# The late units of a routed block: low halves on VectorE, stores of y rows on ScalarE's queue

### What does this kernel compute?

```python
x = x + tanh(g_xattn[0]) * xattn0(layernorm(x), ctx)      # tanh attention over the text
x = x + tanh(g_ffn[0])   * lora_linear(layernorm(x))
x = x + tanh(g_xattn[1]) * xattn1(layernorm(x), ctx)      # 16 heads
x = x + tanh(g_ffn[1])   * moe(layernorm(x))

def moe(x, ...):                                          # per 512 tokens, D = 256
    topk_idx, tw = route(x)                               # 4 of 16 experts per token
    h = einsum("td,edf->etf", x, gate_w)                  # F = 256
    u = einsum("td,edf->etf", x, up_w)
    y = einsum("etf,efd->etd", silu(h) * u, down_w)
    return (combine weights * y).sum(experts) + shared(x) # shared: 2 more experts' width
```

### Which lines change?

From the first late unit on, VectorE instead of GpSimd makes the low half, under a semaphore of its own (`glo_late`), which TensorE's down products and ScalarE's silu wait for. In VectorE's order it stands ahead of the next unit's product. The stores of the late units' y rows are issued by ScalarE one slot after it has copied them, and count on four semaphores of their own.

```diff
+FIRST_LATE = min(v.n for v in UNITS if v.at >= LATE)
...
+        def low_wait(eng, n):
+
+            if n < FIRST_LATE:
+                eng.wait_ge(glo_done, n + 1)
+            else:
+                eng.wait_ge(glo_late, n - FIRST_LATE + 1)
...
                 v = began(T, STORE)
-                if v and v.routed:
-                    if v.late:
-                        sp.wait_ge(y_kept, v.kept)
-                    else:
-                        sp.wait_ge(y_used, v.y_used[0])
-                    rows = y_dram[v.g][v.pair * 2 * P:(v.pair + 1) * 2 * P, :].rearrange("(b p) d -> p b d", p=P)
-                    sp.dma_start(rows, y_rows(v).rearrange("p (b d) -> p b d", b=2)).then_inc(y_stored[v.n % 4], 16)
+                if v and v.routed and not v.late:
+                    sp.wait_ge(y_used, v.y_used[0])
+                    store_rows(sp, v)
...
                 v = began(T, LOW)
-                if v:
+                if v and v.n < FIRST_LATE:
                     n = v.n % 4
                     pool.wait_ge(ghi_done, v.n + 1)
                     pool.tensor_tensor(hid_lo[:, n], tile[:, v.n % 2], hid_hi[:, n], ALU.subtract).then_inc(glo_done, 1)
...
                 if b == 0:
-                    pe.wait_ge(glo_done, v.n + 1)
+                    low_wait(pe, v.n)
...
                     if v.n >= 2:
-                        act.wait_ge(glo_done, v.n - 1)
+                        low_wait(act, v.n - 2)
...
+                v = began(T, STORE)
+                if v and v.late:
+                    act.wait_ge(y_kept, v.kept)
+                    store_rows(act, v)
...
                     if before:
-                        act.wait_ge(y_stored[v.n % 4], before[-1].stored)
+                        act.wait_ge(y_stored[4 + v.n % 4], before[-1].stored)
...
+                v = began(T, LOW)
+                if v and v.n >= FIRST_LATE:
+                    n = v.n % 4
+                    dve.wait_ge(ghi_done, v.n + 1)
+                    dve.tensor_tensor(hid_lo[:, n], tile[:, v.n % 2], hid_hi[:, n], ALU.subtract).then_inc(glo_late, 1)
```

More of the change, by code:

```diff
@@ L149, in plan @@
     entries = y_ps = y_used = y_kept = bank = 0
-    stored = [0] * 4
+    stored = [0] * 8
     freed = []
@@ L176, in plan @@
         if v.routed:
-            stored[n % 4] += 16
-            v.stored = stored[n % 4]
+            stored[4 * v.late + n % 4] += 16
+            v.stored = stored[4 * v.late + n % 4]
     assert nxt == [NPAIR] * GROUPS
@@ L207, in group_stored @@
 def group_stored(g):
-    return [max(v.stored for v in UNITS if v.routed and v.g <= g and v.n % 4 == n) for n in range(4)]
+    return [max([v.stored for v in UNITS if v.routed and v.g <= g and 4 * v.late + v.n % 4 == n], default=0) for n in range(8)]
 def tanh_slots(st):
@@ L374, in build, with store_rows @@
         y_late = [tanh_tiles[:, HRING - 1, n] for n in range(4)]
+        def store_rows(eng, v):
+            rows = y_dram[v.g][v.pair * 2 * P:(v.pair + 1) * 2 * P, :].rearrange("(b p) d -> p b d", p=P)
+            eng.dma_start(rows, y_rows(v).rearrange("p (b d) -> p b d", b=2)).then_inc(y_stored[4 * v.late + v.n % 4], 16)
         def y_rows(v):
@@ L406, in build @@
         xg_loaded = [sem(f"xg_loaded{n}") for n in range(XGRING)]
-        y_stored = [sem(f"y_stored{n}") for n in range(4)]
+        y_stored = [sem(f"y_stored{n}") for n in range(8)]
         place_chain, add_chain = sem("place_chain"), sem("add_chain")
@@ L445, in build @@
             sem(n) for n in ("gate_ps", "up_ps", "silu_done", "g_done", "ghi_done", "glo_done"))
+        glo_late = sem("glo_late")
+        def low_wait(eng, n):
[3 more added lines that the diff above has]
+                eng.wait_ge(glo_late, n - FIRST_LATE + 1)
         y_ps, y_used, y_kept = sem("y_ps"), sem("y_used"), sem("y_kept")
@@ L761, in slot @@
                         for m, count in enumerate(group_stored(g)):
-                            pool.wait_ge(y_stored[m], count)
+                            if count:
+                                pool.wait_ge(y_stored[m], count)
                         if g == 0:
```

### Where does the old version spend its time?

The page is one execution under the profiler, slowest core; times in us unless marked ns, Lnnn a source line. Parts: engine busy times, 40 slices in busy tenths (PEclk is TensorE's granted clock), DMA queues, the critical chain, the costliest instruction groups (busy, mean ns, idle before and its releaser), DMA issues.

```text
span 1577.6 us, 34593 instructions
## 1 busy us (share of the span) xinstructions
PE 1293.9 (82%) x11876; PEld 759.5 (48%) x11876; DVE 957.3 (61%) x2315; ACT 1082.7 (69%) x1781; POOL 592.6 (38%) x557
## 2 busy tenths in 40 slices
PE   4766686887589999997999899979997897688960
PEld 2211241343236554655556455645565676467750
DVE  7895648436954675379646885697458867012323
ACT  3999886967688899877789788876993352222320
POOL 2100121031473221415733445337425553735626
PEclk9777996898799999999999999999999999899995
DMA  6763502301134343344434554444337646459974
GB/s 180 237 204 101 120 1 80 94 20 42 47 97 98 102 128 107 82 113 111 156 91 120 144 168 116 140 110 153 99 112 162 195 121 152 160 141 233 274 204 120
DMA packets 228148, 202.55 MB, mean 128 GB/s; under 512 B 117099, under 2 KB 185875, under 8 KB 227987
## 3 DMA queue, kind: packets, MB, share of 16 engines
q1 hardware_dynamic: 215699, 166.78, 39.1%
q0 software_dynamic: 12288, 33.57, 7.0%
HBM read 107.49 MB, written 67.63 MB: 111 GB/s over the span
## 4 chain that ended last, share of the span: by engine, by line
PE 41%; DVE 24%; ACT 17%; POOL 9%; issue 7%; DMA 2%; POOLq 0%; DVEq 0%; SPq 0%; ACTq 0%
ACT tanh_tiles L1177 14%; PE psF L949 7%; PE psE L796 5%; PE psE L798 4%; PE psE L797 4%; POOL xs_rows L755 3%; PE psY L796 2%; PE psY L798 2%; PE psY L797 2%; DVE xn L1374 2%; DVE stats L1348 2%; PE psF L796 2%; DVE xc L1518 2%; PE psF L1116 2%; PE psF L802 1%
## 5 line engine op out<-in xcount | busy, mean ns | idle before, releaser
L1177 ACT ACTIVATE tanh_tiles<-feat,text_bias 128x512 f32<-128x512 f32 x1232 | 774.6, 713 | 74.5 <-DVE feat L1542 65.4
L949 PE MATMUL psF<-tanh_tiles,wslide 128*32 128x512 f32 x2464 | 374.8, 667 | 58.4 <-ACT tanh_tiles L1177 58.0
L734 POOL TENSOR_TENSOR hid<-tile,hid 128x512 f16<-128x512 f32 x128 | 149.1, 1166 | 369.5 <-ACT hid L1196 368.7
L1566 DVE TENSOR_TENSOR tile<-tile,psE 128x512 f32<-128x512 f32 x128 | 87.5, 684 | 174.8 <-ACT tile L1204 105.3
L782 POOL TENSOR_TENSOR work<-work 128x512 f16<-128x512 f32 (+1 forms) x80 | 94.9, 1189 | 211.4 <-DVE work L1701 211.4
L1196 ACT CAST hid<-tile 128x512 f16<-128x512 f32 x128 | 78.5, 614 | 136.0 <-DVE tile L1566 135.6
L796 PE MATMUL psY<-down,hid 128*128 128x256 f16 x512 | 143.2, 280 | 30.1 <-POOL hid L734 19.0
L755 POOL DMA_INDIRECT xs_rows<-xs,slot_i x128 | 128.5, 1004 | 84.5 <-issue 74.6
L796 PE MATMUL psE<-xg,gate_hi 128*128 128x128 f16 x768 | 143.0, 221 | 13.8 <-DVE tile L1566 7.6
L949 PEld LDWEIGHTS psF<-tanh_tiles,wslide 128*32 128x32 f32 x2464 | 54.2, 113 | 198.7 <-ACT tanh_tiles L1177 150.3
L796 PE MATMUL psE<-xg,up_hi 128*128 128x128 f16 x768 | 146.9, 221 | 1.6 <-ACT tile L1204 1.3
(11 more groups left out here) (301 smaller groups left out, 2846.4 us busy)
## 6 DMA issues: line engine op xcount, KB each, us to landing
down<-down_split SPq DMA_DIRECT2D x208, 256.0 KB
y_rows<-hid SPq DMA_DIRECT2D x54, 256.0 KB
xs_rows<-peakT SPq DMA_DIRECT2D x24, 512.0 KB, 6.3
y_rows<-tanh_tiles SPq DMA_DIRECT2D x42, 256.0 KB
down_split<-hid SPq DMA_DIRECT2D x18, 256.0 KB, 3.1
xscan<-in_x SPq DMA_DIRECT2D x8, 512.0 KB, 5.2
x<-in_x SPq DMA_DIRECT2D x8, 512.0 KB, 4.7
w_lin<-w_split SPq DMA_DIRECT2D x15, 256.0 KB
```

The lines of the kernel that those rows point to most:

```text
L734: pool.tensor_tensor(hid_lo[:, n], tile[:, v.n % 2], hid_hi[:, n], ALU.subtract).then_inc(glo_done, 1)
L949: last = pe.matmul(psF[32 * j:32 * j + 32, RHO, :], wslide[:, c, 31 - g:63 - g], tanh_tiles[:, st.at(SETS, 2 * g + c) % HRING, j], start=g ...
L1177: act.activation(tanh_tiles[:, n % HRING, j], feat[:, c], ACT.Tanh, bias=text_bias[:, c, col:col + 1]).then_inc(h_ready, 1)
L1566: dve.tensor_tensor(tile[:, n], tile[:, n], psE[:, (2 * v.n + 1) % 3], ALU.mult).then_inc(g_done, 1)
```

### How fast was the old version?

| | |
|---|---|
| measured, median of 3 | 1581.48 us |
| the profiled execution | 1579.39 us, span 1577.6 us |
| TensorE matmul busy | 1293.9 us (82%) |
| VectorE busy | 957.3 us (61%) |
| ScalarE busy | 1082.7 us (69%) |
| GpSimd busy | 592.6 us (38%) |
| low half, GpSimd, L734 | 128 times, mean 1166 ns |
| product, VectorE, L1566, same shapes but for the output | 128 times, mean 684 ns |
| TensorE's down products waiting for the low half, 1330 to 1530 us | 17.3 us in 6 waits, longest 4.6 us |

### What was predicted before the run?

The last group's scatters, which its first loads wait for, and VectorE's chain in the eighth step were taken as limits. 1581.5 - 6.3 + 4.5 = 1579.7 us; predicted 1579.5 us, 8 times in 10 between 1571 and 1586.

### Did it help?

About level: a run takes 0.26% less time than it did.

The changed kernel takes 1574.94 us (median of 14 runs) against 1578.85 us for the kernel before on the same chips: a ratio of 0.9974, 95% interval 0.9962 to 0.9987, about 4 us less. The profiled execution took 1577.03 us, its span 1575.3 us.

The account below looks back on a forecast made before the run.

Parts of the forecast that it names:

- what limits the move-up: Last group's start: first gather load waits for the scatters, down weights queue behind it; what follows moves up only 6.3 us.
- 17 - 6.3 = 11 us: Before the last group: of TensorE's 17.3 us waiting for low halves, all beyond 6.3 us becomes waiting for down weights.
- 6.3 us from the scatters: Last group's 32 scatters on GpSimd: without five low halves they take 40.3 us instead of 46.6, ending 6.3 us sooner.
- 4 to 5 us lost on VectorE's chain in the eighth step: Eighth step: VectorE gets 16 low halves, 11 us; 4 to 5 us land on the chain to the last routing.
- moving the stores gives little: Late units' stores, 0.4 us each on SyncE: SyncE has room, so moving them gives little; ScalarE has room for them.
- the last units lose at most a microsecond: Last units: TensorE already busy 47 of 50 us, nothing gained; low halves behind VectorE's gather waits may cost a microsecond.
- The strongest counter-case of the prediction: Eighth step and last group's start: no chain loss, no low-clock restart; about 10 us faster, 1571 us; over 0.5% faster: 0.2.

### Why was the prediction right, and which of its steps were not?

**The main cause.** The forecast was 1579.5 us and a small gain, 1.8 us; the kernel took 1574.94 us against 1578.85, 3.9 us less. The cause is the low halves (`hid_lo = tile - hid_hi`, 1.16 us each on GpSimd): five of them stood among the last group's 32 scatters, which GpSimd issues too and for which that group's first loads wait. With all late low halves on VectorE and the stores left on SyncE the kernel took 0.9967 of the time before (0.9950 to 0.9983), 5.2 us less; with the stores moved alone it took 1.0017 (0.9999 to 1.0035). With only the five low halves among the scatters moved it took 0.9980 (0.9960 to 0.9999), 3.2 us less. With each of these five made twice on GpSimd the scatters took 5.2 us more and the kernel 4.9 us more (1.0031, 1.0015 to 1.0048). So the kernel loses about the time by which GpSimd's other work lengthens the scatters, and by the ratios these five low halves give most of the gain; how much the other 45 add is not shown.

**Right: what limits the move-up.** The prediction said that the units (the blocks of rows that pass through the experts) ahead of the last group move up by more than the scatters, and that this isn't kept, because the last group's first load waits for the last scatter and the down weights queue behind it. TensorE in fact ran ahead and then waited 20.1 us for those weights, and the group's first load followed the last scatter by 1.48 us as before. The wait was longer than the 17 - 6.3 = 11 us or so that the prediction gave it.

**Mis-sized: 6.3 us from the scatters.** The prediction let 32 scatters follow each other every 1.27 us once the low halves are gone, 40.3 us instead of 46.6. The stretch shrank to 43.7 us, by 2.9 us. Two things explain it. First, there is a hole ahead of the 29th scatter: scatters 28 and 29 start 3.26 us apart in the changed kernel, and 3.27 us apart before, where a low half of 1.16 us ran inside that hole. That one was free, and only four gaps closed, from 2.30 to 1.27 us: 4 x 1.03 = 4.1 us. Second, 1.4 us came back, since a scatter that begins while a low half runs on VectorE is longer. From the timelines of the changed kernel, VectorE and then GpSimd:

```profile
1340.98 0.69 DVE L1581 TENSOR_TENSOR hid<-tile,hid 128x512 f16<-128x512 f32 x1 [0.68 <-ACT hid L1208]
```

```profile
1341.03 1.48 POOL L766 DMA_INDIRECT xs_rows<-xs,slot_i  x1 [0.30 <-issue]
```

A scatter of 0.96 us takes 1.48 when it begins 0.05 us after such a low half, and 1.00 to 1.14 us when it begins in the low half's last 0.3 us. One that is under way when the low half begins keeps its 0.96 or 0.97 us. With only the five low halves on VectorE the stretch was 42.9 us.

**Wrong: 4 to 5 us lost on VectorE's chain in the eighth step.** The prediction charged 4 to 5 of the 11 us of new low halves to the chain that leads to the last routing. The step got 0.8 us shorter (147.0 to 146.2 us from the last tanh to the first scatter). Over the eight kernels profiled it was 146.2 to 146.4 us in the four with this step's low halves on VectorE, and 147.0, 147.0, 149.4 and 149.6 us in the four with them on GpSimd. The last two had a granted clock of 0.91 in the 20 us from 60 us behind the last tanh, where the other six had 1.00; whether the low halves have to do with that is open. The prediction counted what VectorE takes on and not what GpSimd's low halves took from it. The timeline of the kernel before, both engines:

```profile
1205.37 1.44 DVE L1449 TENSOR_SCALAR sel<-grank 128x64 f16<-128x64 f32 x1
1205.57 1.17 POOL L734 TENSOR_TENSOR hid<-tile,hid 128x512 f16<-128x512 f32 x1
...
1210.18 2.90 DVE L1650 TENSOR_SCALAR x<-x,film 128x256 f32<-128x256 f32 x4
...
1211.76 1.17 POOL L734 TENSOR_TENSOR hid<-tile,hid 128x512 f16<-128x512 f32 x1
```

The changed kernel's VectorE in the same two places:

```profile
1202.28 0.21 DVE L1465 TENSOR_SCALAR sel<-grank 128x64 f16<-128x64 f32 x1
...
1206.26 1.38 DVE L1671 TENSOR_SCALAR x<-x,film 128x256 f32<-128x256 f32 x4
```

An instruction of 0.21 us took 1.44, ending as GpSimd's low half ended, and four that take 1.38 us together took 2.90 while a low half ran from 1211.76 us. In the whole step 17 low halves (12.6 us) joined VectorE and its busy time rose from 118.3 to 118.9 us. One product of 0.7 us fell out of the stretch, so the rest of its work got about 11 us shorter. The Trainium skill, page "SBUF — State Buffer", section "Who interferes with whom", says that VectorE and GpSimd share a port pair that is an exclusive lock, and that a VectorE instruction in a 2-port mode, or with two SBUF inputs against a GpSimd instruction that reads SBUF, contends for it. The trace agrees in the times (0.21 us became 1.44 us); the ports themselves no run shows.

**Wrong: moving the stores gives little, and the last units lose at most a microsecond.** With the stores alone moved the kernel took 2.7 us more by the ratio, though its interval just reaches no change. In the changed kernel the last units pass every 5.37 us instead of 5.24, 2.2 us over 17. Two kernels whose last units run the code of before had 5.28 and 5.29, so some 1.4 to 2.2 us are the change's. The loss sits in one place: TensorE's pause between a unit's two down parts (start of the last product of one to start of the first of the other), 0.57 us before and 0.73 after, 15 times 0.16 = 2.4 us. With the stores alone moved the pause was 0.74, with the low halves alone moved 0.66 us, and with only the five low halves among the scatters moved 0.63 us, so 0.66 is hardly more than the spread. When TensorE read its expert numbers one slot earlier the pause moved with the read, so it is most likely the read that is longer. Why it is longer when ScalarE's queue stores the rows stayed open.

**Missed: the gathers move.** GpSimd, free of low halves, began the third group's gathers 1.3 us after its last scatter began, instead of 44 us. They crowd the first loads of the last group: the down weights landed in 4.7 us instead of the 3.1 us measured with the gathers held back, and from the first gather load to the first silu it was 12.5 us (10.8 before, 10.1 held back). Holding them back until 1420 us, and then issuing all 32 back to back, gave no gain: the last units then took 5.68 us each and the kernel 0.9990 of the time before (0.9969 to 1.0012).

The strongest counter-case of the prediction had VectorE's idle time take the low halves, and TensorE enter the last group without a restart at the lower clock, for a gain of 10 us. The first half came out by another way: not idle time took the low halves, but the waits for GpSimd that vanished. The second failed on the wait for the weights, behind which TensorE did restart low: in the first three stretches of 5 us from the last group's first gather load its granted clock was 0.50 (the 1.2 GHz level), 0.50 and 0.93, against 1.00, 0.66 and 1.00 before.

**Where it was luck.** The time fell into the range (1571 to 1586 us), but so would that of the kernel before. The scatters gave 3.4 us less than forecast and the eighth step cost 5.3 us less, so the two misses in part cancel. And the stretches of the profiled pair don't account for the timed 4 us. The eighth step and the scatters gave 0.8 + 2.9 us; the stretch from the last scatter to the first silu behind it lost 1.7, the last units 2.2, what follows them 0.6 us. From the last tanh to the end it is 387.8 us before and 388.6 after. Single executions differ by more than that: the 14 of the kernel before by up to 8.4 us.

### What carries over to other kernels?

When an engine issues a series of DMAs that others wait for, an instruction in between can lengthen the series by about its own length (here 1.03 us for each of four low halves of 1.16 us); look first whether one of them falls into a gap that exists anyway. When work moves between GpSimd and VectorE, compare the durations of the same VectorE instructions with and without a GpSimd neighbour: in the eighth step 12.6 us of low halves on VectorE were paid back by about 11 us of longer instructions that vanished. Time two halves of a change apart; here one half gained 5 us and the other probably lost about 3.

### What did the runs show of the hardware that was not expected?

- VectorE instructions on SBUF lasted until GpSimd's tensor_tensor beside them ended: one of 0.21 us took 1.44, and four that take 1.38 us took 2.90.
- The reverse, milder: an indirect DMA's issue on GpSimd took 1.48 us instead of 0.96 when it began 0.05 us into a VectorE tensor_tensor of 0.69 us with both inputs in SBUF, and 1.00 to 1.14 us when 0.17 to 0.30 us of it were left. Those already under way when it began kept 0.96 or 0.97 us.
- In the last group's run of 32 scatters the 29th started 3.26 us after the 28th, with one low half in the gap or none; with two in it, 3.53 us, as in the other gaps that hold two. The first and the third group have the same hole (3.25 to 3.27 us); the second has one of 4.2 to 4.5 us ahead of its 25th scatter instead.
- TensorE's read of two expert numbers stops its products for about 1 us when nothing else covers it ([0.97 <-issue] ahead of the product). Between two down parts the pause was 0.57 and 0.63 us where SyncE's queue stores the rows and GpSimd makes these low halves, 0.66 with the low halves on VectorE, and 0.73 and 0.74 us where ScalarE's queue stores them.
